# Message passes of a graph network: the edge terms go into the gather's slots, and the indirect gather adds to them

## The edit

In the message passes the edge terms are loaded into the slot of `gath` itself, once the matmuls that used it are done. The gather waits for that load and carries `compute_op=ALU.add`: the gathered rows are added in the transfer to what the slot holds. VectorE's add is gone, and ScalarE's relu waits for the gather. The slots of `ea_r` are no longer used. The passes of the first and second networks are as they were.

```diff
                 if way == "msg":
-                    before_it = n["edges", way]
-
                     def load_ea(i, first):
                         for q in range(Q):
                             if not first:
-                                sp.wait_ge(msg_sum, before_it * GROUPS + i * Q + q - Q + 1)
-                            sp.dma_start(ea_r[:, q, :], ea_units[ds((i * Q + q) * P, P), :]).then_inc(ea_in[q], 16)
+                                sp.wait_ge(seg_done, base + i * Q + q - Q + 1)
+                            else:
+                                sp.wait_ge(stored[q], 16 * (laps_before + TRIPS))
+                            sp.dma_start(gath[:, q, :], ea_units[ds((i * Q + q) * P, P), :]).then_inc(ea_in[q], 16)
                     rolled(sp, TRIPS, load_ea)
...
                 for g in range(GROUPS):
                     q = g % Q
+                    if way == "msg":
+                        pool.wait_ge(ea_in[q], 16 * (n["edges", way] * TRIPS + g // Q + 1))
+                        pool.indirect_dma_start(
+                            gath[:, q, :], None, units, bass.IndirectOffsetOnAxis(ap=unit_at[w][:, g:g + 1], axis=0),
+                            compute_op=ALU.add).then_inc(gathered[q], 16)
+                        continue
                     if g >= Q:
                         pool.wait_ge(seg_done, base + g - Q + 1)
...
                         for q in range(Q):
-                            act.wait_ge(msg_sum, n["edges", way] * GROUPS + Q * i + q + 1)
+                            act.wait_ge(gathered[q], 16 * (laps_before + i + 1))
                             act.activation(gath[:, q, :], gath[:, q, :], ACT.Relu).then_inc(msg_ready, 1)
...
-                def message(i, q):
-                    dve.wait_ge(gathered[q], 16 * (laps_before + i + 1))
-                    dve.wait_ge(ea_in[q], 16 * (n["edges", way] * TRIPS + i + 1))
-                    dve.tensor_tensor(gath[:, q, :], gath[:, q, :], ea_r[:, q, :], ALU.add).then_inc(msg_sum, 1)
-
...
                 if way == "msg":
                     dve.tensor_tensor(nat(NA), nat(NA), row(("v_b2", l)).unsqueeze(1).to_broadcast([NT, NTILES, D]),
                                       ALU.add)
-                    message(0, 0)
-                    message(0, 1)
...
-                        if way == "msg" and not (last and q >= Q - 2):
-                            message(i + (q + 2) // Q, (q + 2) % Q)
                         add(g, q % RING, at_[q], first and q == 0)
```

## The program it belongs to

```python
edge_index = jnp.stack([src, dst])
...
def _L2_gnn_ref(x, edge_attr, We, be, W1, b1, W2, b2, gamma, beta, edge_index):
    ...
    ea = jax.nn.silu(edge_attr @ We + be)
    n = x.shape[0]
    for l in range(L):
        msg = jax.nn.relu(x[src] + ea)
        agg = jax.ops.segment_sum(msg, dst, num_segments=n)
        h = x + agg
        h = jax.nn.silu(h @ W1[l] + b1[l]) @ W2[l] + b2[l]
        y = x + h
        ...
    return x
```

## Baseline

| | before |
|---|---|
| time, median of 3 | 11222.4 us |
| profiled execution, its own time | 11205.9 us |
| its span | 11204.2 us |
| PE / PEld busy | 69% / 60% |
| DVE busy | 64% |
| ACT busy | 34% |
| POOL busy | 45% |
| DMA moved, mean | 212 GB/s |
| q1 (hardware DMA) / q0 (software DMA, the gathers) | 36.2% / 29.3% of 16 engines |

### Its profile

How to read it: one execution, slowest core, us unless ns; L and a number is a source line. 1 busy time by engine, 2 the same in 40 slices (tenths; PEclk the granted TensorE clock), 3 DMA queues, 4 the chain that set the end, 5 groups by cost and what they waited for, 6 DMA issues and landing times.

```text
span 11204.2 us, 244656 instructions
## 1 busy us (share of the span) xinstructions
PE 7698.4 (69%) x66330; PEld 6747.7 (60%) x66331; DVE 7172.5 (64%) x16943; ACT 3757.3 (34%) x7598; POOL 4988.4 (45%) x4705
## 2 busy tenths in 40 slices
PE   4699880576876777764797876777768756666563
PEld 3466650565766766653697766766657655555553
DVE  5577760556656657566565797897887975555555
ACT  0122210412504306024402645546446443333333
POOL 0677777154171360640053162360541626656662
PEclk7555555898998998976998998998989977777776
DMA  8666669593864855832895896895968944444455
GB/s 332 186 197 201 197 182 19 203 266 109 324 204 157 305 161 220 256 99 52 260 386 222 314 337 220 323 335 214 329 228 312 337 153 127 128 124 127 127 126 67
DMA packets 1746811, 2371.79 MB, mean 212 GB/s; under 512 B 516003, under 2 KB 1045765, under 8 KB 1746265
## 3 DMA queue, kind: packets, MB, share of 16 engines
q1 hardware_dynamic: 1292060, 1275.33, 36.2%
q0 software_dynamic: 318912, 1049.17, 29.3%
q10 hardware_dynamic: 135677, 45.42, 1.7%
HBM read 1485.10 MB, written 955.49 MB: 218 GB/s over the span
## 4 chain that ended last, share of the span: by engine, by line
PE 21%; issue 12%; DVE 7%; ACT 4%; another core or an unknown queue 4%; SPq 2%; DVEq 1%; DMA 1%; ACTq 1%; POOL 0%; POOLq 0%
PE ps L842 8%; PE ps L821 6%; PE ps L845 2%; SPq L607 2%; PE ps L865 2%; DVE gath L1515 1%; PE ps L867 1%; ACT onehot L1109 1%; ACT gath L1099 1%; ACT big L1235 1%; ACT gath L1125 1%; DVE onehot L1470 1%; ACT onehot L1113 1%; PE ps L856 0%
## 5 line engine op out<-in xcount | busy, mean ns | idle before, releaser
L723 POOL DMA_INDIRECT gath<-msg_units,unit_at_d x2176 | 2332.8, 1072 | 3573.3 <-DMA msg_units<-gath 2583.6
L842 PE MATMUL ps<-onehot,gath 128*128 128x125 f32 x18224 | 2605.0, 296 | 918.2 <-issue 427.0
L842 PEld LDWEIGHTS ps<-onehot,gath 128*128 128x128 f32 x18224 | 2324.7, 204 | 1189.6 <-issue 937.3
L821 PE MATMUL ps<-big,onehot 125*128 x29376 | 1793.2, 221 | 849.8 <-DVE onehot L1470 682.0
L821 PEld LDWEIGHTS ps<-big,onehot 125*128 125x128 bf16 x29376 | 1694.5, 98 | 951.4 <-issue 924.1
L1071 ACT ACTIVATE gath<-ps 128x512 f32<-128x512 f32 x2448 | 1393.1, 596 | 725.3 <-PE ps L821 569.6
L1508 DVE TENSOR_TENSOR onehot<-iota,node_d 128x500 f32<-128x500 f32 x2176 | 1466.1, 674 | 198.3 <-issue 166.1
L1470 DVE TENSOR_SCALAR onehot<-row_b,part 125x512 bf16<-125x512 uint8 x2448 | 1129.4, 482 | 605.1 <-PE ps L821 582.7
L733 POOL DMA_INDIRECT big<-kv_table,src_at x1088 | 1100.5, 1011 | 893.8 <-DVE gath L1602 420.3
L1522 DVE TENSOR_TENSOR big<-big,ps 128x125 f32 x2448 | 689.4, 282 | 839.0 <-PE ps L842 601.0
L695 POOL DMA_INDIRECT rec<-big,idx_ring x832 | 980.0, 1178 | 360.0 <-issue 285.8
(11 more groups left out here) (223 smaller groups left out, 9855.9 us busy)
## 6 DMA issues: line engine op xcount, KB each, us to landing
msg_units<-gath SPq DMA_DIRECT2D x2176, 256.0 KB, 2.3
big<-ea_units SPq DMA_DIRECT2D x1088, 256.0 KB
ea_units<-rec SPq DMA_DIRECT2D x16, 4352.0 KB
rec<-gath SPq DMA_DIRECT2D x272, 256.0 KB, 6.2
big<-rec SPq DMA_DIRECT2D x272, 256.0 KB
big<-in_attr_t SPq DMA_DIRECT2D x208, 256.0 KB
rec<-big SPq DMA_DIRECT2D x1, 43296.0 KB, 152.3
gath<-msg_units,unit_at_d POOLq DMA_INDIRECT x2176
```

The costliest lines, as they stand in the source:

```text
L723: pool.indirect_dma_start(att_slot(q) if way == "attr" else gath[:, q, :], None, units, bass.IndirectOffsetOnAxis(ap=unit_at[w][:, g:g + 1 ...
L821: ins = pe.matmul(ps[:, r, c], hots_t[0:NT, r, c], big16[0:NT, ds(at_[q] + (2 * HT + k) * NODES_PAD, D)], start=k == 0, stop=k == 2)
L842: ins = pe.matmul(ps[:, RING + r, 0:NT], x, hots[:, r, j, :], start=j == 0, stop=j == UNIT - 1)
```

## On the chip

Slower: a run takes 4.3% more time than it did.

The changed kernel takes 11705.0 us (median of 8 runs, 11682.9 to 11712.2) against 11220.8 us of the kernel before (median of 8 runs beside it): a ratio of 1.0433 with a 95% interval of 1.0421 to 1.0444, 484 us slower. The profiled execution has a span of 11696.9 us.

The account below looks back on a forecast made before the run. VectorE was taken to set the beat at 1.56 us a group before, and the DMA engines' extra load to slow it to 2.0 us: 1088 x 0.44 = 480 us more. It predicted 11,690 us, between 11,130 and 12,400 us.

Parts of the forecast that it names:

- VectorE set the beat, and the change takes 685 ns a group from it: Gathering stage, message passes: VectorE's add, one-hots and sum take 1640 ns a group; removing the add's 685 leaves 955 ns.
- An adding gather costs between half as much again and twice as much DMA time; 2.0 us a group, 480 us in all: DMA engines, message stage, 95.5% busy: the adding gather also reads the slot; 0.44 us more over 1088 groups.
- 1.86 us (half as much again): Message stage, low DMA case: 0.76 us edge terms plus 1.10 us gather, 0.30 us a group more, 325 us in all.
- 2.22 us (twice as much): Message stage, high DMA case: the gather's time doubles, 0.66 us a group more, 715 us in all.
- A slot's round (load, gather, relu, matmuls, then the next load) gets longer, and may take most of its 12.5 us: Message stage, 8 slots: load and gather now follow one another; two transfers may take most of 12.5 us at 1.56 us a group.
- At best 100 us are won and the kernel ends at 11,120 us, if the slot's read hides in the waiting of the DMA engines: Message stage, strongest rival: falls to 1.47 us a group, 0.09 us less; chance 0.22 of faster by over 0.2%.
- The 1.47 us of the passes without edge terms: Passes without edge terms: 34 groups in 50 us, DMA engines 0.63 busy, held by GpSimd's issue and the slots.
- the chance of 0.22 for a faster kernel: Whole kernel: chance of faster by over 0.2%, against 0.05 for within 0.2% and 0.73 for slower.
- GpSimd's issue was taken as unchanged: GpSimd, gathering stage: its issue was named only as holding the plain passes at 1.47 us; no added issue time was counted.

## Afterwards

### Why the prediction was right, and what it left out

The main cause of the 484 us is that an indirect gather that adds takes the DMA engines twice the time of a plain one, in a stage where they were already counted as 0.95 busy. Per group the gather's DMA time went from 0.73 us to 1.47 us, and the stage from 1.56 us to 2.0 us for each of 1088 groups. With the adding gather alone put into the kernel before, VectorE's add and separate slots kept, the kernel took 11713.7 us, as long as with the whole change. GpSimd's longer issue of such a gather, 1.54 us in place of 0.95 us, is a second limit close beneath the first.

Point by point:

- *VectorE set the beat, and the change takes 685 ns a group from it.* This held as far as the traces go: before, its add never waited, and after, VectorE is busy 47 us of 100. No run took the add away and left all else as it was.
- *An adding gather costs between half as much again and twice as much DMA time; 2.0 us a group, 480 us in all.* The mechanism was right, and at the upper end: the gathers' queue time doubled, 0.73 to 1.47 us. That the 2.0 us came out so closely is in part luck. The prediction took a value between 1.86 us (half as much again) and 2.22 us (twice as much). It was twice as much, and the beat still wasn't 2.22 us: the counted times of the two queues add up to 2.21 us (1.47 and 0.74) in a beat of 2.0 us, as the counted share goes above one, to 1.08 to 1.10 here. By its own sum the forecast would also be 11,222 + 480 = 11,702 us and not 11,690 us; the kernel took 11705.0 us. That the DMA engines set the beat was shown with 16 slots for the messages in place of 8: the time was 11682.0 us, 0.2% less, with ratios to the kernel before whose intervals overlap, and the gathers only took 22 us to land instead of 7.3 us, at the same 50 groups in 100 us. GpSimd then waited 16.6 us of 100 for edge terms to land.
- The Trainium skill says in DMA: Bandwidth & Descriptors, Rules for kernel authors, that an accumulating DMA reads its destination and writes it later. The trace agrees in so far as the time per gather doubled from 0.73 to 1.47 us with the counted bytes the same. The larger number of packets, 143 in place of 80, is an unlikely cause: a load of the edge terms moves the same 256 KB in 143 packets and took 0.74 us beside them. But it goes through another queue and fetches rows that lie together, so that the second read takes the time is argued here and not shown.
- *A slot's round (load, gather, relu, matmuls, then the next load) gets longer, and may take most of its 12.5 us.* For the changed kernel this doesn't set the beat, as the 16 slots showed. It would have done so even if adding cost nothing: with a plain gather in the same order of load and gather the kernel took 11354.3 us, 1.2% more than before.
- *At best 100 us are won and the kernel ends at 11,120 us, if the slot's read hides in the waiting of the DMA engines.* This is the step that failed. The 1.47 us of the passes without edge terms was taken for the next limit, but those passes have one transfer in a slot's round, and the message passes now have two. The plain gather in the same order took 1.67 us a group, with GpSimd waiting 22.9 us of 100 for the edge terms. So with 8 slots there was nothing to win on this path, even without the cost of adding, and the chance of 0.22 for a faster kernel rested on a gain that this order does not leave.
- *GpSimd's issue was taken as unchanged.* It wasn't: the median issue went from 0.95 to 1.54 us, and without any load of edge terms the adding gathers came at 1.88 us each, GpSimd issuing almost without a pause, and the kernel took 11558.7 us in a single run, 336 us more than before. This second floor lies just under the 2.0 us of the DMA engines, so by this run most of the loss would remain even if the DMA engines were faster. The sum came out right without this term only because the DMA engines were slower still.

What stays open: whether the doubled DMA time is the read of the slot, why GpSimd's issue is drawn out beyond 1.54 us when loads run beside it (1.71 us on average with the adding gather alone in the kernel before), and what the order of load and plain gather would cost with 16 slots. None of these was tried.

### What to carry to other kernels

An add moved from an engine into a transfer isn't free: price it on the DMA queue and on the engine that issues it, and look at the DMA share of that very stage first; here, at 0.95, it had no room for a transfer that takes twice as long. If two transfers that ran side by side into slots of their own are put one behind the other into one slot, work out a slot's round anew: here, with 8 slots, the order alone cost more than the instruction that it saved (11354.3 against 11222.6 us). Doubling the slots is a good test of what is full: if the beat stays and the time to land grows, as here from 7.3 to 22 us, it is the transfers' own rate.

### What the hardware showed that was not expected

- An adding indirect gather of 128 rows of 2 KB takes GpSimd 1.54 us to issue (median of 1088), a plain one of the same shape 0.95 us.
- The software queue's packets rose from 318912 to 388544 over the kernel, 64 more for each of the 1088 adding gathers, while its bytes stayed at 1049.17 MB. The slot's read isn't in the bytes that the profile counts.
- The counted share of the DMA engines goes above one: it stands at 1.10 in the stage where they set the beat, another stretch (2300 to 2350 us of the kernel before) is counted with 1.20, and adding gathers alone, which GpSimd issues at 1.88 us each, are still counted with 0.94. A share of 0.95 in one mix and 1.10 in another can't be compared as distances from full.
